# Shared network of a mixture-of-experts layer: by rounds of 384 tokens with its weights stationary, instead of by tiles of 128

## Chip, cores and metric

The kernel runs on one core of a Trainium2 chip, in one launch, all in float32. The metric is the device time in microseconds. The engines are TensorE (PE, and PEld for its weight loads), VectorE (DVE), ScalarE (ACT), GpSimd (POOL) and SyncE (SP, which here only issues DMAs).

## The reference

32 images of 3x64x64 become 16 patches each, which are normalised, embedded into 256 values, normalised again and given a position. With 32 text tokens an image these are 48 tokens, 1,536 in all.

```
h = concat(tokenise(x), txt)                        # (32, 48, 256)
h = h + attention(layernorm(h))                     # 16 heads of 16, causal
xf = layernorm(h)                                   # 1536 x 256
shared = gelu(xf @ sw1 + sb1) @ sw2 + sb2           # 256 -> 1024 -> 256, for every token
probs = softmax(xf @ router_w + router_b)           # 8 experts
top 2 of probs, their weights scaled to sum 1
residual = sum over the 2 experts of weight * (gelu(xf @ w1[e] + b1[e]) @ w2[e] + b2[e])
h = h + shared + residual
```

Every token passes the shared network and two of eight experts, all of the same size.

## The kernel before

**Tiles and rounds.** The 1,536 tokens are 12 tiles of 128 rows, in four rounds of three tiles (8 images, 384 tokens). The attention stage goes through four rounds of four units (`n` = 0 to 15). In each unit VectorE does `denominators(n)`, `shift(n + 1)`, `select(n - 1)`, ScalarE does `exps(n + 1)`, `put(n)`, `odd_heads(n)`, TensorE transposes the probabilities, makes the scores of unit n + 2 and attends. Into these units the work of neighbouring rounds is placed by hand: `xn_tile`, queries, keys and values of the next round, and the output, normalisation (`tail_normalise`), transposes (`transpose_xf`, copied to `xf_t` by `ffn_input`), router matmuls (`route`), choice (`choose`) and slots (`rank`, `slots`) of earlier ones.

**Precision.** A float32 value is split into a high part, rounded to the fp32r type, and a low part, the rest. A product is three matmuls: high x low, low x high, high x high. GpSimd makes the parts of the weights (`split_layer`: per piece of 1,024 columns a cast, L426, and a subtraction, L431, into `ring`, two slots); ScalarE makes the high and VectorE the low part of activations.

**Feed-forward stage.** There are 43 tiles in one list: 5 shared tiles first (`FIRST`), then 31 sorted tiles (rows grouped by expert), then 7 shared tiles. A shared tile's rows go from SBUF to the tensor `own` in HBM (`store_round`) and come back as `xs`; sorted rows are scattered by GpSimd into `rows` (24 indirect DMAs, L507) and loaded from it. For each tile TensorE does `layer1` (the tile's transposed input is stationary, 512 weight columns move: 12 matmuls), `x_transpose` of the next (2), `layer2` of two tiles before (the transposed hidden tile is stationary, 256 weight columns move: 24) and `h_transpose` of the one before (8). VectorE adds the bias (`bias1`, L1098), ScalarE applies the gelu (L731), and the two evacuate each transpose in parts (`x_evac`, `h_evac`). The two biases are added along the free dimension from copies broadcast to 128 partitions.

**End.** Results of sorted tiles go to `ys` in HBM. When all are stored, GpSimd gathers for each tile of tokens two rows of `ys` (24 indirect DMAs, L584), and VectorE adds them weighted by the gates (`combine`, L1135), while the seven last shared tiles are computed. SP stores each finished tile.

**Order.** Each engine runs one queue in the order of the code; waits are written by hand. Queues that matter: VectorE's and ScalarE's unit bodies (loops over `i`, `u`), VectorE's list behind them (from `residual(last - 1, n)` to `combine_group`), TensorE's list from `rank(last - 2)` on, and GpSimd's list of roots, copies, scatters and splits.

Of the kernel before, what the change touches and what calls it, by code (L numbers as in the profile page):

```python
# [15 lines left out]
P = 128  # L16
# [32 lines left out]
ALL_TILES = TILES + SLOT_TILES  # L49
FIRST = 5  # L50

SORTED = FIRST + SLOT_TILES
# [7 lines left out]
ZEROINGS = 24  # L60

# [30 lines left out]
def program(nc, a, out):  # L92
    ctx = ExitStack()
    with ctx:
# [10 lines left out]
        own = dram("own", [TOKENS, D])  # L105
# [17 lines left out]
        w_t = sb("w_t", [P, 4, KD, D])  # L123
# [13 lines left out]
        xn = sb("xn", [P, R_TILES, D])  # L137
        xn_t = sb("xn_t", [P, KD, R_IMG, KPAD])
# [6 lines left out]
        o_t = sb("o_t", [P, 2, KD, R_TILES, P])  # L145
        xf_s = sb("xf_s", [P, R_TILES, D])
        xf_t = sb("xf_t", [P, R_TILES, KD, P])
# [42 lines left out]
        order_f = sb("order_f", [1, ALL_TILES])  # L190
        need = sb("need", [1, ALL_TILES], I32)
        free_f = sb("free_f", [1, EXPERTS])
# [5 lines left out]
        with ExitStack() as middle:  # L198
# [9 lines left out]
            o_odd = sb_middle("o_odd", [P, 2, QUAD * SEQ])  # L208
        hp = sb("hp", [P, FF])
# [7 lines left out]
        spare_hidden = [sb("h_hi_spare", [P, KF, P], F32R), sb("h_lo_spare", [P, KF, P], F32R)]  # L217

        yr = raw[:, 0:YR_BUFS * TOP * D].rearrange("p (b c d) -> p b c d", b=YR_BUFS, c=TOP)
        sm_tri = xf_t[:, 0, 0, :]  # L220
# [11 lines left out]
            "xf_stored", "rank_mm", "rank_read", "count_mm", "cnt_ready", "slots_ready", "tables_ready", "homes_ready", "scattered", "w1_ready", "w2_ready",  # L232
            "xs0_loaded", "xs1_loaded", "x_tr", "x_high", "x_put", "l1", "hp_ready", "gelu", "h_tr", "ht_hi", "ht_put", "l2", "y_ready",
            "y_stored", *(f"yr{b}_loaded" for b in range(YR_BUFS)),
            "combined", "out_stored")}
# [22 lines left out]
        GROUPS = ([], [0, 1], [2, 3, 4], [5, 6, 7], [8, 9], [10], [11])  # L258
        RANK_AT = 64
        RANK_BANK = (7, 0, 4, 6)  # L260
        COMBINED = sum(GROUPS, [])
        assert sorted(COMBINED) == list(range(TILES))
        assert all(j <= FIRST + b for b, group in enumerate(GROUPS) for j in group)
# [4 lines left out]

        def hidden(t):

            return spare_hidden if isinstance(t, int) and t == ALL_TILES - 2 else (h_hi, h_lo)

        def y_bank(t):

            return 5 if isinstance(t, int) and t == ALL_TILES - 1 else 4
# [24 lines left out]
        def _(sp):  # L300
# [29 lines left out]
            own_v = own.rearrange("(t p) d -> p t d", p=P)  # L330

            def store_round(i):

                sp.wait_ge(S["xf_kept"], R_TILES * (i + 1))
                sp.dma_start(own_v[:, R_TILES * i:R_TILES * (i + 1), :], xf[:, R_TILES * i:R_TILES * (i + 1), :])\
                    .then_inc(S["xf_stored"], 16)
# [28 lines left out]
            for k in range(ZEROINGS):  # L365
                zero_rows(k)
                if k == 2 * ZEROINGS // 3:
                    store_round(0)
# [1289 lines left out]
```

## Time and profile before

| what | value |
|---|---|
| median of three runs | 472.06 us (470.77 to 473.42) |
| profiled execution | 469.11 us |
| its span, first to last instruction | 467.1 us |
| mean granted clock of TensorE | 0.967 of full speed |
| busy, share of the span | PE 90%, PEld 78%, DVE 64%, ACT 36%, POOL 53% |
| chain that ended last | PE 72%, DVE 17%, issue 4%, ACT 3%, DMA 2% |

The span is what the profiler saw between the first and the last instruction; the profiled execution took 2.0 us more than it. Busy shares are averages over stages with different limits. The chain is the work that ended last, followed back from releaser to releaser: an engine's share in it says how long the end waited for it. Idle time of an engine off the chain costs nothing.

### The profile page before, as it was taken

How to read it: one execution, taken by the hardware profiler on the slowest of the kernel's cores; microseconds unless marked ns; L12 is line 12 of the kernel's file. 1: busy time of each engine (PE TensorE's matmuls, PEld its weight loads, DVE VectorE, ACT ScalarE, POOL GpSimd, SP SyncE). 2: the span in 40 equal slices, each digit the busy share in tenths (PEclk: the TensorE clock that was granted, in tenths of full speed). 3: DMA queues.
4: the chain of work that ended last, by engine and by line, in shares of the span. 5: the costliest groups of instructions: out<-in, count | busy, mean ns of one | idle time of the engine just before them, and what ended most of it. 6: DMA issues, size and time to landing. Idle time of an engine off the chain costs nothing.

```text
span 467.1 us, 13804 instructions
## 1 busy us (share of the span) xinstructions
PE 422.5 (90%) x4508; PEld 364.6 (78%) x4509; DVE 300.3 (64%) x824; ACT 170.4 (36%) x370; POOL 245.2 (53%) x236
## 2 busy tenths in 40 slices
PE   3787796978887988999999999999999999999995
PEld 2556474666675767999898899989989998998885
DVE  5684959698798889755544544554454455446784
ACT  2144434444353142333432433343243334323340
POOL 2340314144133687999899987979725600005760
PEclk9899996897999889999999999999999999999999
DMA  7646525244241157354556546465442111113452
GB/s 254 184 148 239 183 93 182 91 147 165 91 149 49 54 193 250 88 192 150 171 183 233 168 147 208 135 225 174 156 128 86 45 45 34 45 34 91 132 154 64
DMA packets 41846, 64.88 MB, mean 139 GB/s; under 512 B 4753, under 2 KB 33041, under 8 KB 41809
## 3 DMA queue, kind: packets, MB, share of 16 engines
q0 software_dynamic: 9664, 33.82, 22.2%
q1 hardware_dynamic: 30720, 30.03, 20.0%
q10 hardware_dynamic: 1424, 0.51, 0.4%
q8 instruction: 26, 0.43, 0.4%
q14 instruction: 12, 0.09, 0.1%
HBM read 41.41 MB, written 22.94 MB: 138 GB/s over the span
## 4 chain that ended last, share of the span: by engine, by line
PE 72%; DVE 17%; issue 4%; ACT 3%; DMA 2%; ACTq 1%; POOL 0%; DVEq 0%
PE ps L1502 50%; PE ps L1531 7%; PE ps L1293 3%; PE ps L1325 3%; DVE pr L861 2%; DMA rw<-in_rw 2%; PE ps L1493 2%; PE ps L1256 2%; PE ps L1308 2%; PE ps L1387 1%; PE ps L1417 1%; DVE lg L844 1%; DVE mx L841 1%; DVE bn L805 1%; DVE sm L853 1%
## 5 line engine op out<-in xcount | busy, mean ns | idle before, releaser
L1502 PE MATMUL ps<-ring,h_hi 128*128 (+1 forms) x672 | 131.3, 288 | 0.0
L1502 PE MATMUL ps<-ring,x_hi 128*128 (+1 forms) x344 | 120.1, 410 | 2.3 <-DVE x_lo L1088 1.9
L1502 PEld LDWEIGHTS ps<-ring,h_hi 128*128 128x128 f32 x672 | 106.0, 188 | 0.1
L431 POOL TENSOR_TENSOR ring<-raw,ring 128x1024 fp32r<-128x1024 f32 x40 | 96.0, 2399 | 3.2
L1502 PE MATMUL ps<-ring,h_lo 128*128 (+1 forms) x336 | 94.4, 281 | 0.0
L722 ACT CAST h_hi<-ps 128x512 fp32r<-128x512 f32 x84 | 45.1, 589 | 119.2 <-PE ps L1531 119.1
L1502 PEld LDWEIGHTS ps<-ring,x_hi 128*128 128x128 f32 x344 | 65.4, 190 | 17.0 <-issue 2.7
L1098 DVE TENSOR_TENSOR hp<-ps,b1s 128x512 f32<-128x512 f32 x86 | 58.5, 690 | 27.7 <-ACT hg L731 18.0
L1502 PE MATMUL ps<-ring,x_lo 128*128 (+1 forms) x172 | 68.2, 397 | 0.0
L1106 DVE TENSOR_TENSOR h_lo<-ps,h_hi 128x512 fp32r<-128x512 f32 x84 | 54.0, 685 | 16.4 <-ACT h_hi L722 16.3
L1502 PEld LDWEIGHTS ps<-ring,h_lo 128*128 128x128 f32 x336 | 64.0, 190 | 0.0
L1113 DVE TENSOR_TENSOR y<-ps,b2s 128x256 f32<-128x256 f32 x36 | 15.3, 424 | 74.4 <-PE ps L1502 74.4
L584 POOL DMA_INDIRECT raw<-ys,home_i x24 | 23.1, 962 | 57.2 <-DVE home_i L1047 50.2
L731 ACT ACTIVATE hg<-hp 128x512 f32<-128x512 f32 x86 | 50.2, 638 | 1.2 <-DVE hp L1098 1.1
L1531 PE MATMUL ps<-ident,hg 128*128 128x128 f32 x344 | 44.6, 273 | 0.7 <-DVE h_lo_spare L1106 0.7
L426 POOL TENSOR_SCALAR ring<-raw 128x1024 fp32r<-128x1024 f32 x40 | 42.3, 1057 | 0.6
L716 ACT CAST x_hi<-ps 128x256 fp32r<-128x256 f32 x43 | 16.1, 374 | 65.0 <-PE ps L1493 65.0
L1531 PEld LDWEIGHTS ps<-ident,hg 128*128 128x128 f32 x344 | 38.6, 140 | 1.0 <-DVE h_lo_spare L1106 0.9
L1502 PEld LDWEIGHTS ps<-ring,x_lo 128*128 128x128 f32 x172 | 32.9, 191 | 6.2
L507 POOL DMA_INDIRECT rows<-xf,slot_i x24 | 25.0, 1042 | 16.1 <-DVE slot_i L956 9.3
L452 POOL TENSOR_TENSOR rstd<-ve,half 128x3 f32<-128x3 f32 (+2 forms) x9 | 7.3, 814 | 43.5 <-DVE ve L817 43.5
L1293 PE MATMUL ps<-xn_t,w_t 128*128 128x384 f32 x64 | 26.2, 556 | 0.2 <-ACT qx L628 0.2
(146 smaller groups left out, 549.4 us busy)
## 6 DMA issues: line engine op xcount, KB each, us to landing
raw<-in_exp_w POOLq DMA_DIRECT2D x16, 1024.0 KB, 6.0
rows<-zero SPq DMA_DIRECT2D x24, 512.0 KB, 5.1
raw<-in_shared_w POOLq DMA_DIRECT2D x4, 1024.0 KB, 5.9
b1s<-in_exp_b POOLq DMA_DIRECT2D x8, 512.0 KB, 6.7
xs<-rows SPq DMA_DIRECT2D x31, 128.0 KB, 2.1
ys<-y SPq DMA_DIRECT2D x31, 128.0 KB, 1.7
px<-in_patches SPq DMA_DIRECT2D x4, 384.0 KB, 6.1
own<-xf SPq DMA_DIRECT2D x4, 384.0 KB, 6.5
```

The costliest lines, as they stand in the source:

```text
L426: g.tensor_scalar(dst(0), piece, 1.0, 0.0, ALU.mult, ALU.add).then_inc(S["w_hi"], 1)
L431: g.tensor_tensor(dst(SPLIT), piece, dst(0).bitcast(F32), ALU.subtract).then_inc(S["w_lo"], 1)
L507: g.indirect_dma_start(rows, bass.IndirectOffsetOnAxis(slot_i[:, c, j:j + 1], 0), xf[:, j, :], None).then_inc(S["scattered"], 16)
L584: g.indirect_dma_start(yr[:, n % YR_BUFS, c, :], None, ys, bass.IndirectOffsetOnAxis(home_i[:, c, j:j + 1], 0))\
L716: s.copy(x_hi[:].rearrange("p k c -> p (k c)"), ps[:, 5, 0:KD * P]).then_inc(S["x_high"], 1)
L722: s.copy(hidden(t)[0][:, 4 * n:4 * n + 4].rearrange("p k c -> p (k c)"), ps[:, 2 + n, :])\
L731: s.activation(hg[:, 512 * n:512 * (n + 1)], hp[:, 512 * n:512 * (n + 1)], ACT.Gelu)\
L1098: e.tensor_tensor(hp[:, 512 * n:512 * (n + 1)], ps[:, n, :], b1s[:, bass.ds(s_, 1), 512 * n:512 * (n + 1)] .rearrange("p o f -> p (o f)"), ...
L1106: e.tensor_tensor(lo[:, 4 * n:4 * n + 4].rearrange("p k c -> p (k c)"), ps[:, 2 + n, :], hi[:, 4 * n:4 * n + 4].rearrange("p k c -> p (k c ...
L1293: last = t_.matmul(side("Q", w, R_TOK), w_t[:, w, k, P * k_out:P * (k_out + 1)], xn_t[:, k, :, 0:SEQ], start=k == 0, stop=k == KD - 1)
L1502: ins = t_.matmul(dst, x_part[:, k, :], w_part, start=(k, c) == (0, 0), stop=(k, c) == (chunks - 1, 2))
L1531: last = t_.transpose(ps[:, 2 + n, P * k:P * (k + 1)], hg[:, c:c + P], ident[:])
```

## The change

The shared network is no longer computed by tiles of 128 tokens but by rounds of 384, in transposed form.

- **Input.** `ffn_input`'s transposes `xf_t` (now two buffers) serve the shared network too. ScalarE casts all three tiles of a round to the high part (`tx_high`, 768 columns), VectorE subtracts (`tx_low`). For rounds 0 and 1 both stand in unit 0 of rounds 2 and 3 of the attention stage; for rounds 2 and 3 they stand at the start of the sorted tiles. The tensor `own`, its four stores and 12 loads are gone.
- **First layer** (`shared1(q, f)`, f = 0 to 7): 128 weight columns are stationary and the 384 tokens move, 6 matmuls of 384 columns; the result has the hidden units on the partitions. ScalarE adds the bias per partition (`b1c`, loaded once, 1,024 elements) and applies the gelu in one operation (`gelu_shared`), or for round 0 in two (`linear`, later `gelu_late`). No transposes of the hidden tile follow: `high` (ScalarE) and `low` (VectorE, both inputs in SBUF) make the parts, with three buffers (`TURNS`).
- **Second layer** (`shared2(q, f)`): the hidden block is stationary, 9 matmuls of 256 columns, three tiles' sums in two banks; `shared_out(q)` adds them to `h`.
- **Order.** Rounds 0 and 1 come ahead of the 31 sorted tiles, interleaved with the last outputs, routes and ranks; rounds 2 and 3 behind them. The sorted loop is unchanged in itself. GpSimd runs all six scatters of round 0 in one go. `combine` runs over tiles 6 to 11 first, then 0 to 5, between the `low` of rounds 2 and 3; the last two stand behind `shared_out(3)`.

The core of the diff:

```diff
-ALL_TILES = TILES + SLOT_TILES
-FIRST = 5
+R_FF = R_TOK
+TURNS = 3
@@ banks, order of the combines and stores
+        GATHERED = (6, 7, 8, 9, 10, 11, 0, 1, 2, 3, 4, 5)
+        STORED = (6, 7, 8, 0, 1, 2, 3, 9, 10, 11, 4, 5)
+        L1_BANK = ((1, 2, 3), (0, 1), (6, 7), (0, 1))
+        Y_BANK = ((2, 3), (6, 7), (2, 3), (6, 7))
@@ SyncE
+            sp.dma_start(b1c[:], a["shared_b1"].rearrange("(f p) -> p f", p=P),
+                         allow_slow_non_contiguous=True).then_inc(S["b1c_loaded"], 16)
...
-            for t in range(FIRST):
-                load(t, t % 2, own_t, t)
-            for i in range(2, ROUNDS):
-                store_round(i)
@@ GpSimd
-            scatter(0, 0, 4)
+            scatter(0, 0, EACH)
             tail_root(last - 1)
-            scatter(0, 4, EACH)
...
                         if o == RING:
-                            pool.wait_ge(gone, (2 - layer) * FIRST)
+                            pool.wait_ge((S["t_l1"], S["t_l2"])[layer], 2 * KF)
@@ ScalarE
+            def tx_high(i):
+                act.wait_ge(S["xf_put"], R_TILES * (i + 1))
+                reach(act, S["t_l1"], KF * (i - 1))
+                s.copy(tx[:, i % 2, 0]..., xf_t[:, i % 2]...).then_inc(S["tx_hi"], 1)
+            def gelu_shared(q, f):
+                act.wait_ge(S["t_l1"], KF * q + f + 1)
+                reach(act, S["t_low"], KF * (q - 1))
+                s.activation(g_of[q % 2][:, f], l1_bank(q, f), ACT.Gelu, bias=b1c[:, f:f + 1])\
+                    .then_inc(S["t_put"], 1)
+            def high(q, f):
...
+                reach(act, S["t_l2"], m - TURNS + 1)
+                s.copy(t_hi[:, m % TURNS], g_of[q % 2][:, f]).then_inc(S["t_high"], 1)
@@ ScalarE, unit body, behind exps, put, odd_heads, xn_tile
+                    if i > 1 and u == 0:
+                        tx_high(i - 2)
@@ ScalarE, behind the units
-            x_evac(0)
+            linear(0)
+            linear(1)
             for n in range(R_TILES):
                 ffn_input(ROUNDS - 2, n)
+            linear(2)
+            linear(3)
             router_exp(ROUNDS - 2)
...
+            for f in range(KF):
+                high(0, f)
+                gelu_shared(1, f)
+                if f + 2 < KF:
+                    gelu_late(f + 2)
@@ VectorE
+            def tx_low(i):
+                dve.wait_ge(S["tx_hi"], i + 1)
+                e.tensor_tensor(tx[:, i % 2, 1]..., xf_t[:, i % 2]..., tx[:, i % 2, 0]..., ALU.subtract)\
+                    .then_inc(S["tx_lo"], 1)
+            def low(q, f):
+                m = KF * q + f
+                dve.wait_ge(S["t_high"], m + 1)
+                e.tensor_tensor(t_lo[:, m % TURNS], g_of[q % 2][:, f], t_hi[:, m % TURNS].bitcast(F32), ALU.subtract)\
+                    .then_inc(S["t_low"], 1)
@@ VectorE, unit body, behind denominators, shift, select, head_normalise
+                    if i > 1 and u == 0:
+                        tx_low(i - 2)
@@ VectorE, behind the units
-            bias1(0, started=False)
             choose(last - 1)
-            x_evac(1)
+            slots(last - 1)
             router_logits(last)
             gates(last - 1)
-            slots(last - 1)
             choose(last)
+            low(0, 0)
+            slots(last)
+            low(0, 1)
+            places()
+            low(0, 2)
+            tables()
+            low(0, 3)
+            gates(last)
...
+            low(1, 0)
+            shared_out(0)
+            for f in range(1, KF):
+                low(1, f)
+            x_evac(0)
+            shared_out(1)
+            bias1(0, started=False)
+            x_evac(1)
+            add_bias(1)
             bias1(1)
             x_evac(2)
+            tx_low(2)
+            tx_low(3)
             h_evac(0)
@@ VectorE, end
+            for f in range(KF):
+                low(2, f)
+                if f > 1:
+                    combine(f - 2)
+            low(3, 0)
+            shared_out(2)
+            for f in range(1, KF):
+                low(3, f)
+                if f % 2:
+                    combine(KF - 2 + f // 2)
+            shared_out(3)
+            for n in range(KF + 2, TILES):
+                combine(n)
@@ TensorE
+            def shared1(q, f):
...
+                for k in range(KD):
+                    at = W1_AT + FF * k + P * f
+                    w_hi = ring[:, s_, at:at + P]
+                    w_lo = ring[:, s_, at + SPLIT:at + SPLIT + P]
+                    for c, (w_part, x_part) in enumerate(((w_lo, 0), (w_hi, 1), (w_hi, 0))):
+                        last = t_.matmul(dst, w_part, tx[:, q % 2, x_part, :, k, :], start=(k, c) == (0, 0),
+                                         stop=(k, c) == (KD - 1, 2))
+            def shared2(q, f):
...
+                for n in range(R_TILES):
+                    tok = slice(P * n, P * (n + 1))
+                    for c, (h_part, w_part) in enumerate(((t_hi, w_lo), (t_lo, w_hi), (t_hi, w_hi))):
+                        last = t_.matmul(y_of(q, n), h_part[:, b, tok], w_part, ...)
...
             rank(last - 2)
+            shared1(0, 0)
             for n in range(R_TILES):
                 output(last, n)
-            x_transpose(0, 0, 0, first=True)
+            shared1(0, 1)
             for n in range(R_TILES):
                 transpose_xf(last - 1, n)
-            layer1(0, need_of(0))
+            shared1(0, 2)
             route(last - 1)
+            shared1(0, 3)
+            shared1(0, 4)
             for n in range(R_TILES):
                 transpose_xf(last, n)
+            shared1(0, 5)
+            route(last)
+            shared1(0, 6)
+            rank(last - 1)
+            shared1(0, 7)
+            shared1(1, 0)
+            shared1(1, 1)
+            rank(last)
+            totals()
+            for f in range(KF):
+                shared2(0, f)
+                if f + 2 < KF:
+                    shared1(1, f + 2)
+            for f in range(KF):
+                if f == 6:
+                    x_transpose(0, 0, 0)
+                shared2(1, f)
...
+            for f in range(2, KF):
+                shared1(2, f)
+            shared1(3, 0)
+            shared1(3, 1)
+            for f in range(KF):
+                shared2(2, f)
+                if f + 2 < KF:
+                    shared1(3, f + 2)
+            for f in range(KF):
+                shared2(3, f)
```

## Rows read from the trace of the kernel before

**Rows 1.** The page: busy time by engine, and the chain by engine.

```profile
PE 422.5 (90%) x4508; PEld 364.6 (78%) x4509; DVE 300.3 (64%) x824; ACT 170.4 (36%) x370; POOL 245.2 (53%) x236
...
PE 72%; DVE 17%; issue 4%; ACT 3%; DMA 2%; ACTq 1%; POOL 0%; DVEq 0%
```

**Rows 2.** The chain in order of time, a sorted tile: start, duration, engine and line.

```profile
305.19 2.80 PE ps L1502 x12
308.21 2.88 PE ps L1502 x24
311.97 2.80 PE ps L1502 x12
```

**Rows 3.** Busy time by stretch: length, five engines, granted clock, DMA share, GB/s.

```profile
157.00:182.00 25.00, 21.07 (x150) 17.49 (x147) 21.75 (x99) 9.48 (x22) 19.38 (x25) 0.93 0.62 204
```

**Rows 4.** Timelines of three engines, attention round 2: start, duration, operation, idle before.

```profile
104.50 0.67 DVE L853 TENSOR_REDUCE sm<-lg 128x4 f32<-128x64 f32 x3
...
111.17 0.17 DVE L906 TENSOR_TENSOR g_lg<-ps,rb 128x24 f32<-128x24 f32 x1
...
105.86 1.24 ACT L618 COPY xn_t<-ps 128x64 f32<-128x64 f32 x8
...
107.89 2.35 POOL L431 TENSOR_TENSOR ring<-raw,ring 128x1024 fp32r<-128x1024 f32 x1
```

**Rows 5.** Timelines of VectorE and ScalarE, attention round 3.

```profile
136.17 0.67 DVE L853 TENSOR_REDUCE sm<-lg 128x4 f32<-128x64 f32 x3 [0.22 <-ACT lg L648]
...
139.08 0.51 ACT L662 ACTIVATE o_odd<-ps,vcols,parity 128x192 f32<-128x192 f32 x1 [2.19 <-PE ps L1417]
```

**Rows 6.** Timelines of VectorE and GpSimd, 184 to 204 us.

```profile
184.35 2.01 DVE L1125 TENSOR_TENSOR h<-h,b2s 128x1792 f32<-128x1792 f32 x1
...
189.47 1.58 DVE L1121 TENSOR_TENSOR h<-h,y 128x256 f32 x1
...
203.02 0.43 DVE L1121 TENSOR_TENSOR h<-h,y 128x256 f32 x1
...
184.85 2.35 POOL L507 DMA_INDIRECT rows<-xf,slot_i  x1 [0.30 <-issue]
...
188.38 2.39 POOL L431 TENSOR_TENSOR ring<-raw,ring 128x1024 fp32r<-128x1024 f32 x1
```

**Rows 7.** Groups of instructions by line: busy us, mean ns of one | idle before.

```profile
L722 ACT CAST h_hi<-ps 128x512 fp32r<-128x512 f32 x84 | 45.1, 589 | 119.2 <-PE ps L1531 119.1
...
L636 ACT ACTIVATE k_t<-ps,vcols 128x384 f32<-128x384 f32 x8 | 4.6, 580 | 2.4 <-PE ps L1293 2.4
...
L1106 DVE TENSOR_TENSOR h_lo<-ps,h_hi 128x512 fp32r<-128x512 f32 x84 | 54.0, 685 | 16.4 <-ACT h_hi L722 16.3
```

**Rows 8.** Timelines of TensorE, VectorE and GpSimd between attention and sorted tiles.

```profile
150.57 0.17 PE L1350 MATMUL ps<-cnt,tri 128*128 128x24 bf16 x1 [0.45 <-issue]
...
152.06 4.51 PE L1325 MATMUL ps<-w_t,o_t 128*128 128x256 f32 x12 [1.20 <-DVE o_t L878]
...
171.98 0.44 PE L1483 MATMUL ps<-cnt,ones 128*128 128x8 bf16 x12
...
179.79 0.19 DVE L1075 CAST free_i<-free_f 1x8 int32<-1x8 f32 x1
...
153.54 0.90 POOL L452 TENSOR_TENSOR rstd<-ve,half 128x3 f32<-128x3 f32 x1 [6.21 <-DVE ve L817]
```

**Rows 9.** The chain from the fourth sorted tile on, and timelines at the end.

```profile
216.66 2.80 PE ps L1502 x12
...
455.81 6.06 PE ps L1502 x48
...
442.08 2.83 DVE L1135 SCALAR_TENSOR_TENSOR h<-raw,gate,h 128x256 f32<-128x256 f32 x6
...
423.98 1.06 POOL L584 DMA_INDIRECT raw<-ys,home_i  x1 [50.17 <-DVE home_i L1047]
```

**Rows 10.** Busy time by stretch, three microseconds in the fill.

```profile
167.00:170.00 3.00, 3.00 (x9) 2.29 (x8) 2.66 (x12) 2.65 (x4) 3.00 (x6) 0.55 0.26 90
```

More of the change, by code:

```diff
@@ L480, in _ @@
                 load_raw(0, layer)
-            for o in range(RING):
-                for layer in range(2):
-                    load_bias(o, layer)
+            load_bias(0, 1)
+            for layer in range(2):
+                load_bias(1, layer)
             def head_bias(i):
@@ L1167, in _ @@
+            dve.wait_ge(S["h_new"], R_TILES * ROUNDS)
+            add_bias(0)
+            low(0, 6)
+            low(0, 7)
+            low(1, 0)
+            shared_out(0)
+            for f in range(1, KF):
+                low(1, f)
+            x_evac(0)
+            shared_out(1)
+            bias1(0, started=False)
+            x_evac(1)
+            add_bias(1)
             bias1(1)
             x_evac(2)
-            slots(last)
+            tx_low(2)
+            tx_low(3)
             h_evac(0)
-            places()
@@ L1172, in _ @@
-            tables()
-            gates(last)
             bias1(2)
             x_evac(3)
-            shared_out(0, h[:, 0, :])
+            sorted_out(0)
             h_evac(1)
-            add_bias()
-            first = ch.n
-            with dve.Fori(3, FIRST + 2) as t:
-                ch.loop(t - 3, first, 1)
-                bias1(t)
-                x_evac(t + 1)
-                shared_out(t - 2, tile_of(h, t - 2))
-                h_evac(t - 1)
-            ch.leave(first, 1, FIRST - 1)
@@ L1206, in combine_group @@
-            def combine_group(t):
-                dve.wait_ge(S["y_ready"], t + 1)
-                for j in GROUPS[t - SORTED]:
-                    combine(COMBINED.index(j))
-            for t in range(SORTED + 2, ALL_TILES - 1):
-                bias1(t)
-                x_evac(t + 1)
-                add_shared(t - 2)
-                h_evac(t - 1)
-                combine_group(t - 2)
-            t = ALL_TILES - 1
-            bias1(t)
-            h_evac(t - 1)
-            add_shared(t - 2)
@@ L1222, in _ @@
-            h_evac(t)
-            combine_group(t - 2)
-            for n in (t - 1, t):
-                add_shared(n)
-                combine_group(n)
+            t = SLOT_TILES - 1
+            with dve.Fori(3, t) as n:
+                bias1(n)
+                x_evac(n + 1)
+                sorted_out(n - 2)
+                h_evac(n - 1)
+            bias1(t)
+            sorted_out(t - 2)
+            h_evac(t - 1)
+            homes()
+            sorted_out(t - 1)
+            h_evac(t)
@@ L1574, in _ @@
-            TURN = 6
-            assert (ALL_TILES - 2 - FIRST) % TURN == 0
-            with pe.Fori(0, (ALL_TILES - 2 - FIRST) // TURN) as turn:
-                first_t = TURN * turn + FIRST + 1
+            t = SLOT_TILES - 1
+            TURN, AT = 6, 6
+            assert (t - AT) % TURN == 0
+            for n in range(2, AT):
+                layer1(n, need_of(n))
+                x_transpose(n + 1, (n + 1) % 2, (n + 1) // 2)
+                layer2(n - 2)
+                h_transpose(n - 1)
```

317 lines of the change are left out of this document (178 added, 139 removed).

## The prediction

> **What bounds the kernel now.** I read the page's busy shares and its chain first: TensorE is busy 90% of the span and carries 72% of the chain; VectorE carries 17% [rows 1]. The chain in order of time then shows why: in the sorted stretch one tile costs 6.78 us (305.19 to 311.97), of which twelve matmuls of 512 columns take 2.80 and 24 of 256 columns 2.88, so 0.233 and 0.120 us each; the other 1.1 us are ten 128x128 transposes [rows 2]. So from the fourth sorted tile on only TensorE's work counts. Earlier it does not: between 157 and 182 us TensorE is busy 21.07 us of 25 while VectorE is busy 21.75 [rows 3], and in the attention rounds VectorE's instructions follow each other without a gap (the next unit starts at 104.50 right behind the normalisation) [rows 4]. There a wait on VectorE moves everything behind it.
>
> **The shared tiles on TensorE (removed work).** A round of three tiles now has 8 x 6 matmuls with 384 moving columns and 8 x 9 with 256. No row has 384 columns; between 0.120 us for 256 and 0.233 for 512 [rows 2] it is bounded from both sides, and I take the middle, 0.177, since both rows lie near one line (0.44 ns a column and 7 ns). So 1.06 us for a column block's first layer, 1.08 for its second, 17.1 us a round, 68.5 for four. Twelve tiles of 6.78 were 81.3: 12.8 us less work. At 0.120 it would be 23.6 less, at 0.233 only 2.0 less. The Trainium skill (TensorE: Matmul & The Clock Gate, Back-to-back issue gap) gives an isolated gap of N/2.4 + 2.5 ns, an estimate of 162 ns for 384 columns; the trace's 512 columns take 233 where that rule gives 216, so I stay with the row, and by the rule the sum would be 2.7 us smaller.
>
> **Two waits added in the attention rounds.** In unit 0 of rounds 2 and 3 VectorE now runs tx_low, which waits for ScalarE's tx_high, which stands behind ScalarE's whole unit (put, odd_heads, and in round 2 the three xn_tile). Queued behind tx_low on VectorE is the next unit's denominators and shift, for which exps, the transposes and the attention matmuls of TensorE wait.
> Round 2: VectorE would be free at 104.50. ScalarE ends xn_tile at 105.86 + 1.24 = 107.10 [rows 4]; tx_high, 768 columns, costs 0.8 (a cast of 512 columns takes 0.589 [rows 7], an ACTIVATE of 384 0.58), to 107.9. Just then GpSimd's 2.35 us subtraction starts at 107.89 [rows 4], which blocks a VectorE operation with both inputs in SBUF (below), so tx_low (0.9, from 0.685 for 512 columns [rows 7]) ends at about 111.0. The following unit needs 4.5 us without that collision, to 115.5, where router_logits' end now lies at 111.7 [rows 4]: +3.8. If VectorE wins the race, +3.0.
> Round 3: VectorE would go on at 136.17; odd_heads ends at 139.08 + 0.51, since its attention matmul stands behind route(1) on TensorE [rows 5]. tx_high to 140.4, tx_low to 141.3: +5.1, of which 0.4 is idle already in the old chain: +4.7. Together +8.5; the bounds are 5 (half absorbed where TensorE is the one waited for) and 12.
>
> **The fill between attention and sorted tiles,** in the old times (all shifts by the 8.5 above). TensorE starts at 150.57; outputs (4.5 us), transposes, routes, ranks and totals run until 172.4 [rows 8], about 9.7 us of pure work which stays. The old fill had two first layers there; the new one puts eight blocks of round 0 and two of round 1 (10.6 us) into the same gaps. The router's chain sets the end: choose(2), slots(2), router_logits(3), choose(3) have one order more but no bias1 and x_evac among them, and I find rank(3) again at 171.9. Then 8 blocks of second layer with 6 of first: 15.0 us; VectorE's places and tables (until 179.79 + 0.19 in the old order [rows 8]) stand between low(0,1) and low(0,3) and let block 3 wait 0.5. End 188.3; shared_out(0) ahead of low(1,1) costs 0.7; eight blocks of round 1 end at 197.7. Three sorted tiles start up in 14.7 us (13.3 of work, the rest x_evac behind shared_out(1) and bias1), so the fourth sorted first layer would start at 212.4, where it now starts at 216.66 [rows 9], with one shared tile more done: -4.2.
> Waits added here: high and gelu_shared on ScalarE are 0.5 us each, three a block, 1.6 in 2.14 us of TensorE: hidden by it, and it costs the difference if TensorE is quicker. GpSimd runs all six scatters of round 0 ahead of tail_root(2): two more at 1.27, in 6.21 us of idle time [rows 8]: nothing. The own-row stores and 12 loads leave SP's queue; the b1c load (1,024 elements) has over 100 us before its reader: nothing.
>
> **The port that VectorE and GpSimd share.** h+y, both inputs in SBUF, takes 0.43 us undisturbed and 1.58 where GpSimd's 2.39 us subtraction runs; it ends 0.3 behind it [rows 6]. All 32 low, both tx_low(2), (3) and add_bias have this form; the old steady loop's operations read PSUM and are not held. GpSimd starts splitting expert 0 at about 187 (189 after the lows have held up some scatters) and runs on beyond 215: cast 1.06, subtraction 2.4, again and again. So low(1,1) to low(1,7) get one turn per GpSimd operation, 2.2 us a pair-mean against TensorE's 1.08, with t_hi/t_lo buffered only three deep. Followed turn by turn, round 1 ends at 201.6, not 197.7: +3.9. add_bias(1), tx_low(2) and tx_low(3) then stand ahead of h_evac(0), with three blocks of up to 2.4: +2.8. Together +6.7; below, 0 (the three buffers cover all), above, 10 (every block a full subtraction). What is late next is expert 0's W1, told at about 198, before its reader.
> A row shows a scatter stretched from 0.96 to 2.35 us under add_bias, which has two SBUF inputs [rows 6]; the Trainium skill (SBUF — State Buffer, the box on VectorE blocking a software DMA) states this of 2-port perf-mode operations alone. By its rule the lows would delay no scatter and W1 would come 2 us sooner; by the row they do. Neither reaches the sum, since W1 isn't last, but the row moves where the lows collide.
>
> **The steady stretch and the end.** Unchanged loop: 27 periods of 6.78 to the last sorted first layer, 183.0 us. From there: one first layer, three second layers, two h_transpose, 16 + 16 blocks: 47.4, with waits 3.5 (h_evac twice 0.7, the gelu ahead of round 3 0.8, shared_out(2) and combine(6) ahead of low(3,1) and low(3,2) 1.2): 50.9. Sum 233.9. Now it is 216.66 to 461.87 = 245.2 [rows 9]: -11.3. The gathers start 2.6 us behind the last y, 30 us before the end of TensorE, at 2.5 a pair (now from 423.98 [rows 9]); combines 0 to 9 fit between lows. Behind the last matmul stood one add and one combine (1.5) and the store; now three adds (1.1) and two combines (0.95 each: 2.83 for three [rows 9]), with the handing over +1.8.
>
> **Sum.** Attention +8.5, fill -4.2, port +6.7, steady and end -11.3, tail +1.8: +1.5. The profiled execution had a span of 467.1 in 469.11 us, so 468.6 in 470.6; the median of the runs shown stands 2.95 above the profiled one: 473.5. What a measurement of this kernel can tell from no change is 0.5%, 2.4 us; the forecast lies inside it, gain and loss cancel.
>
> **Rivals.**
> Faster by the port: lows and GpSimd pass each other, or the buffers cover it. For it: six halves of combines ran in 2.83 us beside the gathers, without a stretch [rows 9]; against: h+y at 189.47 [rows 6]. 473.5 - 6.7 = 466.8. Chance 0.2.
> Faster by the attention wait: the stall of VectorE is absorbed by TensorE's own queue. For it: TensorE is late too around 140; against: in round 2 the chain runs through VectorE without a gap. Without the 8.5: 465.0. Chance 0.1.
> Slower by the clock: between 167 and 170 us TensorE had a granted clock of 0.55, at 1.2 of its 2.4 GHz, after it had been idle on and off before [rows 10]; outputs at 152.06 took 4.51 us for twelve [rows 8]. The new waits leave TensorE idle for about 4 us in both rounds, and if it then falls to the lower level for the 8 projections, 12 outputs, scores and transposes behind each, these take some 2.5 us more each time: +5, 478.5. It decides from the first such spell on the chain beyond those of now. For it: the 0.55. Against: the fill becomes denser, which may save the spell at 167. Chance 0.2.
> The forecast holds 0.5.
>
> **How the numbers follow.** The forecast's own range is 469 to 478 (attention 5 to 12, port 0 to 10, 384 columns nearer one end, not all at once). With both faster cases and the slower one inside: 464.5 to 480.5 for 8 in 10. Faster by over 0.5% (below 469.7): 0.2 + 0.1 and a tenth of the forecast's case, 0.34. Slower (above 474.4): 0.2 and two fifths of the forecast, 0.40. Same: 0.26.
>
> **What would show it.** tx_low preceded by 3 us or more of idle VectorE, released by ScalarE; lows at 0.43 in round 0 and at 1 to 2.7 in round 1 while GpSimd casts and subtracts; blocks of 1.06 and 1.08 us on TensorE; the last sorted first layer 183 us behind the fourth; 47 us of work behind it. It would be wrong if 384 columns took 0.233 (+10.8), if the gathers or the shared weights' second load made the closing rounds wait, or if VectorE's idle before tx_low is under 1 us.

## The result: 1.5% slower, and the profile after

The changed kernel took 476.02 us (median of 14 executions, 473.33 to 478.93) and the kernel before beside it 472.5 (median of 14, 465.32 to 475.24): 1.0153 times, 95% interval 1.0108 to 1.0197. The ratio leaves out executions of a kernel that lie over 1.5% above its fastest, so it is larger than that of the medians (1.007); what lies behind that spread is an answer of its own, below. The profiled execution took 477.81 us with a span of 476.0, against 469.11 and 467.1.

Busy time of each engine, and the granted clock in 40 slices of the span, from the page of the kernel after:

```profile
PE 412.3 (87%) x4436; PEld 360.5 (76%) x4437; DVE 291.7 (61%) x793; ACT 179.2 (38%) x386; POOL 248.1 (52%) x232
...
PEclk9998996995997999799999999999999999999996
...
PE 68%; DVE 17%; issue 4%; ACT 4%; DMA 3%; POOL 2%; ACTq 1%; DVEq 0%
```

TensorE is busy for less time than before (412.3 us against 422.5 [rows 1]) and has a smaller share of the chain, while the span grew by 8.9 us. The stationary weights did what was counted on: work left TensorE. Four stretches between milestones that both traces have say where the time went. choose(1) is this line of the kernel before (start, us, engine, line, operation):

```profile
148.27 0.17 DVE L917 TENSOR_REDUCE g_red<-g_exp 128x3 f32<-128x24 f32 x1
```

| stretch | before | after | change | predicted |
|---|---|---|---|---|
| start to VectorE's choose(1) (last part of the attention rounds) | 148.27 | 155.92 | +7.65 | +8.5 |
| from there to the fourth sorted tile's first layer | 68.39 | 73.96 | +5.6 | +2.5 (fill -4.2, port +6.7) |
| from there to TensorE's last matmul | 245.2 | 233.5 | -11.7 | -11.3 |
| from there to the end of the span | 5.2 | 12.6 | +7.4 | +1.8 |

The sum is +8.9 where +1.5 was forecast. Two terms were right within a microsecond; the fill was 3 us too small, the tail 5.6. A second profile of the changed kernel (472.0 us, granted clock 0.957 where this one has 0.948; among the experiments below) gives +7.6, +4.0, -11.9 and +5.2, in sum +4.9. So the attention term and the gain of the long stretch repeat, and about half of the +8.9 belongs to this execution.

**Attention.** VectorE's timeline of the kernel after (start, us, engine, line, operation, in brackets the idle time before it and what ended it), in unit 0 of rounds 2 and 3 (tx_low), and choose(1):

```profile
107.53 0.96 DVE L946 TENSOR_TENSOR tx<-xf_t,tx 128x768 fp32r<-128x768 f32 x1 [3.12 <-ACT tx L666]
...
143.08 0.96 DVE L946 TENSOR_TENSOR tx<-xf_t,tx 128x768 fp32r<-128x768 f32 x1 [4.40 <-ACT tx L666]
...
155.92 0.17 DVE L986 TENSOR_REDUCE g_red<-g_exp 128x3 f32<-128x24 f32 x1
```

Where VectorE had gone on at 104.50 and 136.17 [rows 4, 5], it now stands still for 3.12 and 4.40 us until ScalarE's cast has ended. In round 2 it started 0.15 us ahead of GpSimd's subtraction (107.68) and took its plain 0.96 us, so the branch "VectorE wins the race" came true. With its +3.0 in place of +3.8 the forecast's term is 7.7, against 7.65 measured.

The wait reaches TensorE. Its timeline in round 3 of the kernel after:

```profile
145.67 1.53 PE L1469 MATMUL ps<-ident,pr 128*112 128x128 f32 x6 [3.96 <-DVE pr L923]
```

The granted clock of the 5 us behind it was 0.60. In the kernel before no wait of TensorE on VectorE between 135 and 160 us is above 1.2 us.

**Fill.** TensorE, VectorE and GpSimd around the hand-over to round 1, kernel after:

```profile
187.73 1.75 DVE L1195 TENSOR_TENSOR h<-h,b2s 128x1536 f32<-128x1536 f32 x1
...
194.32 1.09 DVE L1206 TENSOR_TENSOR h<-ps,h 128x256 f32<-128x256 f32 x3 [0.57 <-PE ps L1643]
195.32 7.17 DVE L1188 TENSOR_TENSOR t_lo<-late,t_hi 128x384 fp32r<-128x384 f32 x4
202.97 1.59 DVE L1188 TENSOR_TENSOR t_lo<-late,t_hi 128x384 fp32r<-128x384 f32 x1 [0.47 <-ACT t_hi L698]
...
198.12 0.58 PE L1643 MATMUL ps<-ring,t_hi 128*128 128x256 f32 x1 [2.76 <-DVE t_lo L1188]
198.50 0.42 PE L1643 MATMUL ps<-ring,t_lo 128*128 128x256 f32 x1
...
188.04 2.28 POOL L496 DMA_INDIRECT rows<-xf,slot_i  x1 [0.30 <-issue]
...
218.45 4.41 DVE L946 TENSOR_TENSOR tx<-xf_t,tx 128x768 fp32r<-128x768 f32 x2
...
224.37 0.38 PE L1570 MATMUL ps<-ring,h_hi 128*128 x1 [2.33 <-DVE h_lo L1170]
```

The port contention is there: a low takes 0.56 us undisturbed, four of round 1 take 7.17, and the seven low(1,1) to low(1,7) keep VectorE from 195.32 to 208.55, 13.2 us. Both tx_low in front of h_evac(0) take 4.41 us instead of 1.9. A scatter that starts under add_bias(0) (187.73) takes 2.28 us instead of 0.96. TensorE waits 2.76 us at 198.12 and 2.33 at 224.37. The windows of that stretch show the clock (us of the window, its length, then busy us of each engine, the granted clock, DMA share and GB/s):

```profile
198.00:204.00 6.00, 5.88 (x27) 5.84 (x28) 5.53 (x5) 1.77 (x3) 5.25 (x4) 0.50 0.19 41
204.00:210.00 6.00, 5.50 (x41) 4.98 (x41) 4.45 (x5) 1.40 (x3) 5.83 (x4) 0.97 0.50 191
```

Behind the 2.76 us wait TensorE worked for 6 us at a clock of 0.50, that is 1.2 GHz, with 27 matmuls where the next window of the same length holds 41. It looks like the missing term, but it cost nothing. The same window of the kernel in which only the order of gathers and stores is changed (below):

```profile
198.00:204.00 6.00, 4.57 (x34) 4.03 (x33) 6.00 (x5) 2.79 (x5) 5.25 (x4) 1.00 0.21 58
```

The clock there is 1.00, in the second profile of the changed kernel 0.72. Yet in all five profiles whose lows of round 1 read SBUF and whose tx_low(0) and tx_low(1) stand in unit 0, the first sorted first layer starts 53.8 to 54.0 us behind choose(1). VectorE's lows set the end of round 1, and slower matmuls only filled time that TensorE would have waited.

Behind the second wait the clock did cost time. From 224.37 to the next first layer at 229.63 (the fourth sorted tile's; in the chain's order it is entered at 229.88) 5.26 us pass, and 5.1 in two of the variants below; the second profile of the same kernel, at a clock of 1.00 from 224 to 230, needs 3.76, the kernel without that wait 3.74. So the 3.1 us by which the fill was too small are made up like this: 1.5 are the clock behind the second wait; 0.9 are the rest of the sorted tiles' start, which takes 18.4 us at full clock and was put at 17.5; and 0.7 came before it, where round 0 ended 1.8 us sooner than counted and round 1 took 15.8 us instead of 13.3.

**Blocks and steady stretch.** Two column blocks in the kernel after's chain in order of time (start, us, what):

```profile
450.03 1.04 PE ps L1626 x6
451.07 2.17 PE ps L1643 x18
```

Six matmuls of 384 columns take 1.04 us and nine of 256 take 1.08: 0.174 and 0.120 each, so the value between the rows for 256 and 512 columns [rows 2] held (0.177 was taken). By the isolated gap of the Trainium skill that the prediction weighed (TensorE: Matmul & The Clock Gate, Back-to-back issue gap) the estimate was 0.162; the measured one lies 12 ns above. The 27 periods to the last sorted first layer took 182.0 us (183.0 were forecast), the work behind it 51.8 (50.9).

**Tail.** First and last gather on GpSimd and the stores on SyncE's queue in the timeline of the kernel after:

```profile
432.28 1.06 POOL L575 DMA_INDIRECT raw<-ys,home_i  x1 [47.12 <-DMA ys<-y]
462.49 0.94 POOL L575 DMA_INDIRECT raw<-ys,home_i  x1 [0.31 <-issue]
...
453.71 15.75 SPq L381 DMA_DIRECT2D out<-h  x12
```

The end of its chain of waits:

```profile
462.49 5.08 DMA raw<-ys,home_i
467.57 0.03 issue
467.60 0.49 DVE h L1211
```

And the waits of SyncE's queue behind 430 us (for what; us in total, times, longest):

```profile
SPq L381 <- DVE h L1206: 24.7, 2, 24.3
...
SPq L92 <- DMA out<-h: 6.1, 1, 6.1
```

The stores of the kernel before, in the timeline of SyncE's queue:

```profile
436.38 27.56 SPq L395 DMA_DIRECT2D out<-h  x12
```

There the twelve stores were spread over 27.56 us. Now the first in the queue, tile 6, waits 24.3 us for shared_out(2), and all twelve leave within 15.75 us, beside the last gathers. The last gather lands after 5.08 us, four microseconds behind the last matmul, and the queue is empty 6.1 us after the last store. Of the +7.4, half lies between the last matmul and the end of the last combine (5.2 us, before 1.5), half between that and the end of the span (7.4, before 3.7).

### The profile page after: what moved, and what is told of

Read it like the earlier page. It is cut to its first block, busy times and chain, and to the rows that moved or that the text cites. A ratio compares the mean times of both kernels' runs of the same rounds, so it can differ in the third digit from the quotient of the medians.

```text
span 476.0 us, 13103 instructions
## 1 busy us (share of the span) xinstructions
PE 412.3 (87%) x4436; PEld 360.5 (76%) x4437; DVE 291.7 (61%) x793; ACT 179.2 (38%) x386; POOL 248.1 (52%) x232
## 3 DMA queue, kind: packets, MB, share of 16 engines
q1 hardware_dynamic: 28432, 26.89, 17.5%
## 4 chain that ended last, share of the span: by engine, by line
PE 68%; DVE 17%; issue 4%; ACT 4%; DMA 3%; POOL 2%; ACTq 1%; DVEq 0%
PE ps L1570 37%; PE ps L1626 6%; PE ps L1643 6%; PE ps L1597 6%; PE ps L1364 3%; DVE pr L923 2%; PE ps L1327 2%; DMA rw<-in_rw 2%; PE ps L1379 1%; PE ps L1561 1%; DVE bn L867 1%; DVE lg L906 1%; PE ps L1488 1%; DVE mx L903 1%; DVE sm L915 1%
## 5 line engine op out<-in xcount | busy, mean ns | idle before, releaser
L1570 PE MATMUL ps<-ring,h_hi 128*128 x496 | 98.1, 291 | 3.8 <-DVE h_lo L1170 2.3
L1570 PE MATMUL ps<-ring,x_hi 128*128 x248 | 85.3, 405 | 1.6 <-DVE x_lo L1152 1.6
L1570 PEld LDWEIGHTS ps<-ring,h_hi 128*128 128x128 f32 x496 | 80.6, 194 | 4.7 <-issue 4.7
L1570 PE MATMUL ps<-ring,h_lo 128*128 x248 | 70.8, 285 | 0.0
L1177 DVE TENSOR_TENSOR y<-ps,b2s 128x256 f32<-128x256 f32 x31 | 13.2, 424 | 68.7 <-PE ps L1570 68.7
L1570 PEld LDWEIGHTS ps<-ring,x_hi 128*128 128x128 f32 x248 | 46.6, 188 | 11.4 <-issue 2.1
L1570 PE MATMUL ps<-ring,x_lo 128*128 x124 | 48.2, 389 | 0.0
L1643 PE MATMUL ps<-ring,t_hi 128*128 128x256 f32 x192 | 41.0, 300 | 4.0 <-DVE t_lo L1188 3.8
L1626 PE MATMUL ps<-tx,ring 128*128 128x384 f32 x192 | 38.2, 341 | 1.5 <-ACT g_even L675 0.8
L1643 PEld LDWEIGHTS ps<-ring,t_hi 128*128 128x128 f32 x192 | 33.4, 204 | 5.3 <-DVE t_lo L1188 5.3
L1626 PEld LDWEIGHTS ps<-tx,ring 128*128 128x128 f32 x192 | 32.4, 189 | 2.2 <-issue 2.1
```

Source lines behind the costliest of these rows:

```text
L1570: ins = t_.matmul(dst, x_part[:, k, :], w_part, start=(k, c) == (0, 0), stop=(k, c) == (chunks - 1, 2))
L1626: last = t_.matmul(dst, w_part, tx[:, q % 2, x_part, :, k, :], start=(k, c) == (0, 0), stop=(k, c) == (KD - 1, 2))
L1643: last = t_.matmul(y_of(q, n), h_part[:, b, tok], w_part, start=f == 0 and c == 0 and n % 2 == 0, stop=f == KF - 1 and c == 2 and n > 0)
```

## Experiments

**Moving the wait.** Only the place of tx_low(0) and tx_low(1) on VectorE changes: unit 2 instead of unit 0 of the same round.

```diff
-                    if i > 1 and u == 0:
-                        tx_low(i - 2)
...
+                    if i > 1 and u == 2:
+                        tx_low(i - 2)
```

> The changed kernel, with VectorE's tx_low(0) and tx_low(1) moved from unit 0 to unit 2 of attention rounds 2 and 3 (ahead of residual); ScalarE's tx_high stays. Theory A (VectorE's wait for ScalarE delays everything behind it, 2.7 us in round 2 and 5.0 in round 3): the wait of 3.1 and 4.4 us before tx_low goes, 0.9 of work in round 3 stays, the router's choose(1) starts some 6.8 us earlier (155.9 to 149.1), and the time falls from 1.015 of before to 1.001. Rival B (the wait only uncovers idle time that TensorE has there anyway): choose(1) starts less than 2 us earlier, ratio above 1.010.

Measured: 1.0019 (0.9975 to 1.0062), median 468.26. tx_low(1) now runs without any idle time before it, in VectorE's timeline of this kernel:

```profile
144.23 0.95 DVE L946 TENSOR_TENSOR tx<-xf_t,tx 128x768 fp32r<-128x768 f32 x1
```

choose(1) is at 147.13, 8.8 us earlier than after (6.8 were expected), and what follows comes earlier with it. TensorE's 3.96 us wait in round 3 is gone as well. Moving two 0.95 us instructions by two units takes back the whole loss: the cost was not the work but where it waited.

**The same two operations in the kernel before.** ScalarE casts and VectorE subtracts the 768 columns of a round in unit 0 of rounds 2 and 3, into a buffer that nobody reads. Two semaphores go with them, one of which keeps the next copies into `xf_t` behind the subtraction; the trace shows no wait of ScalarE for it.

```diff
+                    if i > 1 and u == 0:
+                        act.wait_ge(S["xf_put"], R_TILES * (i - 1))
...
+                        s.copy(dx[:, 0], xf_t[:]...).then_inc(S["dx_hi"], 1)
...
+                    if i > 1 and u == 0:
+                        dve.wait_ge(S["dx_hi"], i - 1)
+                        e.tensor_tensor(dx[:, 1], xf_t[:]..., dx[:, 0]..., ALU.subtract)
```

> The kernel before, with one part of the change added: ScalarE's cast and VectorE's subtraction of 768 columns in unit 0 of attention rounds 2 and 3, into a buffer that nobody reads; its output is unchanged. Theory A: the attention stage ends 7.7 us later and so does everything, ratio 1.016. Rival B: the two instructions are work of 1.8 us on VectorE at most, ratio at or below 1.004.

Measured: 1.0219 (1.0160 to 1.0278), median 477.71, above the 1.016 expected, and no less than the whole change costs (the intervals overlap). VectorE's timeline of this kernel in round 2:

```profile
110.14 2.90 DVE L1011 TENSOR_TENSOR dx<-xf_t,dx 128x768 fp32r<-128x768 f32 x1 [3.52 <-ACT dx L704]
```

The wait is as in the kernel after (3.52 us, there 3.12); here GpSimd won the race and the 0.96 us subtraction took 2.90. In round 3 the wait is 4.39 us, TensorE again stands still for 3.96, and choose(1) comes at 159.82. The attention term is shown from both sides: added to the old kernel it costs 10 us against the executions on the same chip, 7 against the mean of all of them, and taken from the new one it gives 6 back.

**The lows of round 1 without the port.** low(1,1) to low(1,7) subtract from a bank of PSUM instead of the gelu's buffer, so that only one input is in SBUF; the low part of round 1 is then of other data, and the shared network's output of that round is wrong.

```diff
-                e.tensor_tensor(t_lo[:, m % TURNS], g_of[q % 2][:, f], t_hi..., ALU.subtract)
+                src = ps[:, 2, 0:R_TOK] if q == 1 and f else g_of[q % 2][:, f]
+                e.tensor_tensor(t_lo[:, m % TURNS], src, t_hi..., ALU.subtract)
```

> The changed kernel, with low(1,1) to low(1,7) reading their first operand from a quiet PSUM bank instead of SBUF, same size; so the shared network's values of round 1 are wrong, all else is done. Theory A (they wait for GpSimd's casts and subtractions, because both inputs are in SBUF): each takes 0.56 us instead of 1.3 to 2.6, the stretch from the end of round 0's second layer to the first sorted first layer falls from 14.7 us to 10.0, the half-level clock behind the idle time goes too; ratio 1.015 to 1.005. Rival C (the lows aren't last, it is ScalarE's high waiting for a free buffer, or the clock alone): the stretch stays above 13 us, ratio above 1.012.

Measured: 1.0154 (1.0096 to 1.0212), no gain in the time; the 1.005 expected did not come. In the trace the lows' wait did go: the 2.76 us became 0.57, and the first sorted first layer began 47.9 us behind choose(1) instead of 53.9. So the port cost 6.0 us in round 1, where the forecast had 3.9. The fourth sorted first layer began at 223.05 instead of 229.63, but much of this was given back at 259 us. A piece of this kernel's chain of waits:

```profile
252.73 2.41 POOL ring L416
255.14 1.03 POOL ring L411
...
256.25 2.37 POOL ring L416
...
259.11 3.17 PE ps L1571 x7
```

And the longest of TensorE's waits there:

```profile
PE ps L1571 <- POOLq L436: 2.1, 1, 2.1
```

Once TensorE arrives earlier it waits until 259.1 for GpSimd's split of an expert's weights. This wait is 2.1 us, and the tile behind it, with a granted clock of 0.86 from 260 to 270, takes 8.3 us from first layer to first layer instead of 6.74. So some 3.7 of the 6.6 us are lost again, and the sorted tiles end 2.6 us earlier than after's (first gather 429.64, not 432.28). The port term is real but sits in front of a second one, GpSimd's own queue and the clock behind it. Why not even the 2.6 us show in the time is open; the interval is 5 us wide.

**tx_low(2) and tx_low(3) into the sorted loop.** They leave the start-up of the sorted tiles and stand in tiles 22 and 23.

```diff
-            tx_low(2)
-            tx_low(3)
...
+            for n in (22, 23):
+                bias1(n)
+                x_evac(n + 1)
+                tx_low(n - 20)
+                sorted_out(n - 2)
+                h_evac(n - 1)
...
```

> The changed kernel, with tx_low(2) and tx_low(3) moved from ahead of h_evac(0) into the idle time of sorted tiles 22 and 23. Theory A (4.4 us of VectorE ahead of h_evac(0) let layer2(0) wait 2.3 us, and the idle time costs another 1.8 us at half clock): layer2(0) starts right behind x_transpose(3) and takes 2.9 us instead of 4.6, the fourth sorted first layer starts 4 us earlier (229.9 to 226), ratio 1.015 to 1.007. Rival C (h_evac(0) waits for ScalarE's h_hi and gelu anyway; the clock spell comes regardless): under 1 us.

Measured: 1.0141 (1.0087 to 1.0196). From choose(1) to the fourth sorted first layer its trace has 69.6 us where the two traces of the changed kernel have 73.7 and 72.2, and the 2.33 us wait for h_lo is gone. In the time it is 0.001 alone, less than the interval can tell, and not the 1.007 expected.

**The changed kernel again,** to share its neighbours' chip:

> The changed kernel once more, so that it shares its runs of the kernel before with the variants beside it. All theories: 1.015 of the kernel before (1.011 to 1.020), mean granted clock 0.94 to 0.96.

Measured: 1.0183 (1.0101 to 1.0265), median 476.02 again. Its trace has choose(1) at 155.85, the last matmul at 461.6, and the span ends 10.4 us behind it.

**The order of the stores.** Gathers, combines and stores in plain order, so that six stores need no result of the closing rounds.

```diff
-        GATHERED = (6, 7, 8, 9, 10, 11, 0, 1, 2, 3, 4, 5)
-        STORED = (6, 7, 8, 0, 1, 2, 3, 9, 10, 11, 4, 5)
+        GATHERED = tuple(range(TILES))
+        STORED = tuple(range(TILES))
...
```

The waits of the stores, of shared_out and of the combines are changed to fit the new order.

> The changed kernel with the tokens gathered, added and stored in plain order 0 to 11, so that the first six stores need no result of the shared network's last two rounds and leave during them. Theory A (the twelve stores held back behind the residual of round 2, and let go in one bunch over the last gathers, cost the tail most of the 5.6 us that it was mis-sized by): from the last combine to the end 6.5 us become about 3.5, and the last landing (5.1 us from issue) shortens by about 1: 4 us less, 1.007 of before. Rival B (the end is set by the chain of 24 gathers that starts 3 us after the last sorted row is written, whatever the stores do): under 1.5 us less, 1.012 or more.

Measured: 1.0115 (1.0040 to 1.0190), median 473.59, 2.4 us below the changed kernel beside it where 4 were expected; the two intervals overlap, so the trace has to carry the reading. The stores in this kernel's timeline, the wait of the queue at the end, and the last landing in its chain:

```profile
439.39 25.69 SPq L380 DMA_DIRECT2D out<-h  x12
```

```profile
SPq L92 <- DMA out<-h: 3.6, 1, 3.6
```

```profile
460.58 2.90 DMA raw<-ys,home_i
463.51 0.50 DVE h L1210
```

The stores are spread over 25.69 us again, the last landing takes 2.90 us instead of 5.08 (4.23 in the second profile of the changed kernel), the queue is empty 3.6 us after the last store (6.1 and 5.1), and from the last matmul (461.5) to the end it takes 7.6 us: nearly the 5.2 + 1.8 of the prediction.

**Half the gathers.** Only the first of two expert rows is gathered, and added with both gates; the stores stay held back.

```diff
-                for c in range(TOP):
+                for c in range(1):
...
```

> The changed kernel with only the first of a token's two expert rows gathered, and added with both gates (the second expert's row is left out of the output): 12 gathers instead of 24, the stores' order as in the changed kernel. Rival B (the chain of gathers sets the end): the gathers are done about 16 us earlier, the last combine follows the PE's end at 463.4 us by 3 us instead of 5.2, and with fewer bytes in flight the stores end sooner: 3 to 5 us less, 1.005 to 1.009 of before. Theory A (the held-back stores): under 1.5 us less, 1.012 or more.

Measured: 1.0140 (1.0064 to 1.0216), median 474.77, 1.2 us below the changed kernel, less than the intervals can tell. The last combine ends 3.0 us behind the last matmul now (5.2 and 4.4 in the two profiles of the changed kernel), yet 9.7 us pass from the last matmul to the end, and the queue is empty 5.8 us after the last store, since the stores are still bunched. With the order undone the same stretch was 7.6 us. The traces speak for theory A, with the chain of gathers close behind; the times alone don't decide.

**All three edits.**

> The changed kernel with three edits at once: tx_low(0) and tx_low(1) moved from unit 0 to unit 2 of their attention round, tx_low(2) and tx_low(3) moved to sorted tiles 22 and 23, and the tokens gathered, added and stored in plain order. Theory (the loss lies in the two attention waits, the lows of round 1 behind GpSimd's port, and the bunched tail, and the stationary weights' gain stays): 1.002 with the first edit alone, about 1 to 4 us less by the second, 3 to 4 us less by the third: 0.984 to 0.994 of before. Rival C (the time given back goes to the granted clock, or to GpSimd's queue of expert weights, which made PE wait 2.1 us at 259 us where the lows of round 1 were not waited for): 0.997 to 1.003.

Measured: 0.9819 (0.9738 to 0.9901), median 460.62: 11 us under the kernel before, and by the middle of the intervals more than the single gains added together (0.021 under the changed kernel's ratio, found 0.036). Three more runs on one chip, with 17 executions of the kernel before beside them (median 473.18), were to say why.

> The changed kernel with tx_low(0) and tx_low(1) moved from unit 0 to unit 2, as before, to stand beside the two that follow. Both theories: 0.998 to 1.006 of the kernel before (1.0019 measured).

> The same with the plain order of gathers and stores as well (without the move of tx_low(2) and tx_low(3)). Theory A (the single edits add up): 0.0068 less than the kernel beside it, 0.995 (0.990 to 0.999). Theory B (the order is worth more once the attention no longer waits, since all three edits together gave 0.036 where the single ones sum to about 0.021): 0.982 to 0.990.

> All three edits once more, on another execution. Against the kernel beside it with two edits this gives the worth of tx_low(2) and tx_low(3) in sorted tiles 22 and 23. Theory A (edits add up, as 1.2 us measured alone with the median and about 4 by its profile): 0.985 to 0.993, that is 1 to 5 us under the kernel with two edits. Theory B (the port spell is hidden once the rest is right): no more than 1 us under it, and 0.978 to 0.986.

Measured: tx_low moved alone 0.994 (0.987 to 1.001), median 471.24; with the plain order 0.9842 (0.9728 to 0.9957), 461.92; all three 0.9762 (0.9650 to 0.9875), 459.55. The intervals overlap, so the worth of the third edit, 2.4 us by the medians, is not settled, nor whether the order is worth more than 2.4 us once the attention no longer waits. That the three together are faster than the kernel before is shown twice, by 10.9 and 13.6 us of the medians. TensorE's remaining waits from 190 us on in the last of them:

```profile
PE ps L1652 <- DVE t_lo L1187: 4.3, 4, 1.3
PE ps L1579 <- DVE x_lo L1151: 1.6, 2, 1.2
```

**What the executions say together: the granted clock.** Every execution but the first 14 of the kernel before lists its mean granted clock (all that do are counted here). It was above 0.960 in 21 of 45 executions of the kernel before, in 0 of 20 of the changed one, and in 1 of 24 of its four variants that keep the wait in unit 0. In the kernel before with the two operations added it was 0 of 6. Where tx_low stands in unit 2 it was 23 of 42. So where two instructions wait tells whether about half of the executions have a mean clock above 0.960, or next to none. Time follows it: the kernel before took 467.2 us on average above 0.960 (21) and 474.6 from 0.950 to below 0.957 (7). At like clock the changed kernel is little slower: 475.9 (10) against 474.6 (7) from 0.950 to below 0.957, 474.4 (4) against 471.6 (10) from 0.957 to 0.960, so 1.3 to 2.8 us. This compares executions by what they had, it is no experiment. Over all executions the means are 476.1 and 470.7, the mean clocks 0.952 and 0.961. The windows of one stretch name a place; kernel after, then with tx_low in unit 2 (two profiles):

```profile
140.00:150.00 10.00, 6.04 (x149) 5.17 (x150) 6.57 (x28) 2.50 (x5) 0.00 (x0) 0.66 0.01 2
```

```profile
140.00:150.00 10.00, 7.38 (x123) 5.15 (x122) 9.52 (x47) 3.67 (x9) 6.10 (x6) 0.83 0.23 81
```

```profile
140.00:150.00 10.00, 7.39 (x137) 5.37 (x130) 9.28 (x45) 3.67 (x9) 6.19 (x6) 0.96 0.23 81
```

All six profiles of changed kernels with the wait have 0.66 to 0.71 in this window; the five without have 0.72 to 0.96, the kernel before 0.88. The traces say more: in all seven profiles with the wait, the old kernel with the two operations among them, TensorE stands still for 3.96 us in round 3, and the granted clock of the 5 us behind it is 0.50 to 0.67. None of the other six has such a wait there. So the profiles point to a slow spell behind the wait that lowers the mean of each execution, and not to two kinds of execution; for the executions that were not profiled this is not shown. The Trainium skill (TensorE: Matmul & The Clock Gate, Part 1: The HAM clock gate) states that the throttled level is the default, that activity releases it, and that the cold part of one kernel differs from run to run; the traces agree, with 0.50 to 0.67 behind the 3.96 us wait and 0.60 and 0.50 there in two profiles of one kernel. Why some executions of one kernel see more of the lower level than others is not shown.

## Why the prediction was right and wrong

The time lay inside the stated range and the chance of slower was the largest, but the likeliest case, no change, did not come. By its steps:

- *Attention +8.5:* right. +7.65 in the trace (7.7 by the branch that came true), tx_low behind 3.12 and 4.40 us of idle VectorE released by ScalarE, the race won in round 2. The upper branch was real as well: the kernel before with the two operations lost it (2.90 us).
- *Fill -4.2 and port +6.7:* right in what happens and where (lows of round 1 at 0.6 to 2.7 us, 13.2 for seven; tx_low 4.41 for two; W1 not last), too small by 3.1. Two things were mis-sized. The lows of round 1 were put at +3.9, and without the port the stretch was 6.0 us shorter; round 0, which ended 1.8 us sooner than counted, hid most of that. And the work behind the second wait was priced at full clock, 1.5 us; the slow clock behind the first wait cost nothing, since VectorE was last there. Lows of round 0 took 0.56 us, not 0.43. That the lows would delay scatters didn't show: five scatters that began ahead of a low beside them kept 0.96 to 0.97 us, and only the one under add_bias(0) was stretched. "What is late next" was named too mildly: GpSimd's weights are 2.1 us late as soon as the lows no longer are.
- *384 columns at 0.177:* measured 0.174. *Steady and end -11.3:* measured -11.7, out of a loop shorter than forecast by 1.0 and closing work longer by 0.9.
- *Tail +1.8:* wrong, +7.4 in the profile and +5.2 in the second one. It counted instructions on VectorE only, not the last gather's landing nor the emptying of the store queue. The twelve stores' order was in the diff and not followed: tile 6 stands first and waits for shared_out(2), so what lay spread over 27.56 us came in one bunch, beside which the last gather landed later. With the order undone the tail measured 7.6 us, 0.6 more than the 7.0 predicted.
- *Rival "slower by the clock", +5, chance 0.2:* its mechanism (new waits leave TensorE idle in both rounds, so work behind them runs at 1.2 GHz) is what the traces show: 3.96 us of waiting in round 3, then 0.50 to 0.67. How much of the miss in the time it carries is an estimate: the forecast's own sum held at like clock (+1.3 to +2.8 against +1.5), which leaves some 3 to 4 us of the 5.4 between the means to the clock. The counterargument, that a denser fill would save the spell at 167 [rows 10], was partly true: the changed kernel has 1.00 from 150 to 190, but its attention rounds lost more (0.66 from 140 to 150).
- *Rivals of the faster side:* the port did not pass for free, and VectorE's stall was not absorbed.

That the sum fits at like clock is partly luck: the profiled executions' terms add up to +8.9, with the tail and the fill mis-sized in the same direction, and that execution's clock was 0.948 against 0.967. How much of +5.6 and +7.65 is clock inside the trace can't be separated from the wait itself.

## What to carry to other kernels

An operation that waits for a slower engine belongs where its input has long been ready, even if its own work is one microsecond: put it one or two units behind its producer, and price a stall of TensorE with the matmuls behind it at 1.2 GHz, since here every profile with the 3.96 us stall had a granted clock of 0.50 to 0.67 in the 5 us behind it. Add that price only where TensorE is last: where VectorE was, a clock of 0.50 for 6 us cost nothing. When order tables of combines and stores change, follow the first entry of the in-order queue to what it waits for. When a restructuring shows a large gain in one stage and none in the sum, look for the two or three placements that give it back; here three of them turned 1.5% slower into 2% faster.

## What was not expected of the hardware

Two instructions of 0.95 us, waited for 3 to 4.4 us each, cost 7 to 10 us when added to the old kernel. With twelve stores of 128 KB leaving within 15.75 us beside the gathers, the last gather landed after 5.08 us and the queue was empty after 6.1; with the stores spread over 25.69 us it was 2.90 and 3.6. A VectorE subtraction of 384 columns with both inputs in SBUF took 0.56 us alone and up to 2.74 in company of GpSimd's splits, 13.2 us for seven.

A scatter that starts under an addition of VectorE with two SBUF inputs (add_bias) ends 0.83 to 0.84 us behind that addition, in three traces: 187.20 behind 186.36 in the kernel before [rows 6], 190.32 behind 189.48 in the kernel after, and 190.07 behind 189.24 with the plain order of stores. The five scatters of the kernel after that started ahead of a low were not held.
